# A gated grid convolution on one core: stores moved to SyncE's queue, ScalarE's row sum moved, head and tail reordered

## What was changed

All stores of x go from ScalarE's queue to SyncE's, which now issues everything from the fifth image's loads on in one fixed order: store of an image's first third, two loads, stores of its second and third thirds, one load. ScalarE's sum of the first row now stands ahead of a take that waits for TensorE. In the last image chunk 7 is seeded and taken by ScalarE instead of by VectorE. In the head the first piece of VectorE's left addition is cut in two, GpSimd copies the top row ahead of mending the columns (for every image), and stay_busy after the first statistics is called with 1 instead of 2.

```diff
--- before.py
+++ after.py
@@ -2,6 +2,7 @@
 import concourse.bass as bass
 from concourse import mybir
 from contextlib import ExitStack
+from itertools import islice
 
 IMAGES, CH, H, W = 32, 128, 96, 96
 GROUP = 4
@@ -66,6 +67,8 @@
         return range(CHUNKS) if t == LAST else (0, 1, 6, 2, 3, 7, 4, 5, 8)
 
     def kind(t, q):
+        if t == LAST and q == CHUNKS - 2:
+            return SEEDED
         return ADDED if t == LAST and q % KINDS == MIXED else q % KINDS
 
     def taken(t, q, by_dve):
@@ -248,12 +251,51 @@
                 sp.dma_start(x_third(0, j, 0, HPIX), x_dram[0, :, at:at + HPIX]).then_inc(first_half_in[j], 16)
                 sp.dma_start(x_third(0, j, HPIX, HPIX), x_dram[0, :, at + HPIX:at + TPIX]).then_inc(x_in[0][j], 16)
             sp.dma_start(params[:, :], params_dram).then_inc(params_in, 16)
-            for n in range(THIRDS, IMAGES * THIRDS):
+            def store(t, j):
+                for q in third_at(t, j):
+                    wait_taken(sp, t, q)
+                if t >= 2:
+                    wait_stored(sp, t - 2, j)
+                at = j * TPIX
+                sp.dma_start(out_dram[t, :, at:at + TPIX], x_third(t, 0, at, TPIX)).then_inc(out_stored[t % 2][j], 16)
+
+            def store_last(q):
+
+                wait_taken(sp, LAST, q)
+                if q == 6:
+                    wait_stored(sp, LAST - 2, 2)
+                sp.dma_start(out_dram[LAST, :, q * CPIX:(q + 1) * CPIX],
+                              x_chunk(LAST, q)).then_inc(out_stored[LAST % 2][2], 16)
+
+            for n in range(THIRDS, SLOTS * THIRDS):
                 load(n // THIRDS, n % THIRDS)
+            loads = ((n // THIRDS, n % THIRDS) for n in range(SLOTS * THIRDS, IMAGES * THIRDS))
+
+            def load_next(count):
+                for t, j in islice(loads, count):
+                    load(t, j)
+
+            for t in range(LAST):
+                store(t, 0)
+                if t:
+                    load_next(2)
+                store(t, 1)
+                store(t, 2)
+                load_next(1)
+            store(LAST, 0)
+            store(LAST, 1)
+            store_last(6)
+            store_last(7)
             for b in range(BANKS):
                 sp.wait_ge(last_banks_taken, b + 1)
                 at = PIX - CPIX + b * BANK
                 sp.dma_start(out_dram[LAST, :, at:at + BANK], x_third(LAST, 0, at, BANK)).then_inc(last_banks_stored, 16)
+            for j in range(THIRDS):
+                wait_stored(sp, LAST - 1, j)
+            wait_stored(sp, LAST, 0)
+            wait_stored(sp, LAST, 1)
+            wait_stored(sp, LAST + 2, 2)
+            sp.wait_ge(last_banks_stored, 16 * BANKS)
 
         @block.scalar
         def _(act):
@@ -337,22 +379,6 @@
                 act.wait_ge(chunk_mixed, t * CHUNKS + q + 1)
                 act.wait_ge(bias_ready, t + 1)
                 nc.scalar.activation(x_chunk(t, q), ps_chunk(q), ACT.Identity, bias=of(bias, t)).then_inc(act_took, 1)
-
-            def store(t, j):
-                for q in third_at(t, j):
-                    wait_taken(act, t, q)
-                if t >= 2:
-                    wait_stored(act, t - 2, j)
-                at = j * TPIX
-                act.dma_start(out_dram[t, :, at:at + TPIX], x_third(t, 0, at, TPIX)).then_inc(out_stored[t % 2][j], 16)
-
-            def store_last(q):
-
-                wait_taken(act, LAST, q)
-                if q == 6:
-                    wait_stored(act, LAST - 2, 2)
-                act.dma_start(out_dram[LAST, :, q * CPIX:(q + 1) * CPIX],
-                              x_chunk(LAST, q)).then_inc(out_stored[LAST % 2][2], 16)
 
             act.dma_start(mean_mix[:, :], mean_mix_dram).then_inc(mean_mix_in, 16)
             nc.scalar.preload_act_table_set("natural_log_exp_and_others")
@@ -376,19 +402,16 @@
                 take_bias(t)
                 if soon:
                     square(t + 1, 2)
-                if t:
-                    store(t - 1, 2)
                 take(t, 0)
                 seed(t, 3)
                 if soon:
                     square(t + 1, 3)
                     take(t, 2)
-                    take(t, 3)
                     if later:
                         sum_first_row(t + 2)
+                    take(t, 3)
                     seed(t, 6)
                     square(t + 1, 4)
-                    store(t, 0)
                     square(t + 1, 5)
                     take(t, 5)
                     take_moments(t + 1)
@@ -401,24 +424,15 @@
                     exp_gate(t + 1)
                     if later:
                         square(t + 2, 0)
-                    store(t, 1)
                     scale_weights(t + 1)
                     if later:
                         square(t + 2, 1)
                 else:
                     take(t, 3)
                     seed(t, 6)
-                    store(t, 0)
-                    store(t, 1)
+                    seed(t, 7)
                     take(t, 6)
-                    store_last(6)
-                    store_last(7)
-            for j in range(THIRDS):
-                wait_stored(act, LAST - 1, j)
-            wait_stored(act, LAST, 0)
-            wait_stored(act, LAST, 1)
-            wait_stored(act, LAST + 2, 2)
-            act.wait_ge(last_banks_stored, 16 * BANKS)
+                    take(t, 7)
 
         @block.gpsimd
         def _(pool):
@@ -472,16 +486,17 @@
 
             def fix_top(t):
                 s = s_rows(t, 0, 0, TROWS)
-                pool.wait_ge(lefts_added, 4 * t + 3)
+                pool.wait_ge(first_summed, t + 2)
+                nc.gpsimd.tensor_copy(s[:, 0, :], top[t % 2][:, 0, :]).then_inc(s_ready[0], 1)
+                pool.wait_ge(lefts_added, 4 * t + 4)
                 nc.gpsimd.tensor_tensor(s[:, 1:TROWS, 0:2], s[:, 1:TROWS, 0:2], edge[t % 2][:, 1:TROWS, :],
                                         ALU.add).then_inc(s_ready[0], 1)
-                nc.gpsimd.tensor_copy(s[:, 0, :], top[t % 2][:, 0, :]).then_inc(s_ready[0], 1)
-                pool.wait_ge(s_ready[0], S_STEPS[0] * t + 1)
+                pool.wait_ge(s_ready[0], S_STEPS[0] * t + 2)
                 nc.gpsimd.tensor_tensor(s[:, 1, :], s[:, 1, :], top[t % 2][:, 1, :], ALU.add).then_inc(s_ready[0], 1)
 
             def fix_middle(t):
                 s = s_rows(t, 1, 0, TROWS)
-                pool.wait_ge(lefts_added, 4 * t + 4)
+                pool.wait_ge(lefts_added, 4 * t + 5)
                 nc.gpsimd.tensor_tensor(s[:, :, 0:2], s[:, :, 0:2], edge[t % 2][:, TROWS:2 * TROWS, :],
                                         ALU.add).then_inc(s_ready[1], 1)
 
@@ -648,7 +663,8 @@
                 add_first(j, 0)
                 add_first(j, 1)
             sum_last_row(0)
-            start_top(0)
+            add_left(0, 0, 1, MIDDLE // 2)
+            add_left(0, 0, 1 + MIDDLE // 2, MIDDLE - 1 - MIDDLE // 2)
             take_var(0)
             take_dev(0)
             refine_rstd(0)
@@ -738,7 +754,7 @@
                 pe.wait_ge(w_ready, t + 1)
                 pe.wait_ge(s_ready[j], S_STEPS[j] * (t + 1))
                 if how == SEEDED:
-                    pe.wait_ge(seeded, t * 3 + q // KINDS + 2)
+                    pe.wait_ge(seeded, t * 3 + -(-q // KINDS) + 2)
                 elif t or q >= KINDS:
                     wait_taken(pe, *place_before(t, q))
                 if how == MIXED:
@@ -781,7 +797,7 @@
                 wait_x(pe, 0, j)
                 stay_busy(j, HPIX, THIRDS - j)
             mix_stats(0)
-            stay_busy(2, 0, 2)
+            stay_busy(2, 0, 1)
             pe.wait_ge(params_in, 16)
             mix_hidden(0)
             mix_gate(0)
```

## The computation

```python
# x: (32, 128, 96, 96)
def _gn(v, G=32, eps=1e-5):
    g = v.reshape(B_, G, C_ // G, H_, W_)
    m = jnp.mean(g, axis=(2, 3, 4), keepdims=True)
    s = jnp.var(g, axis=(2, 3, 4), keepdims=True)
    return ((g - m) / jnp.sqrt(s + eps)).reshape(v.shape)

def _L0_conv_ref(x, w_fc1, w_fc2, gcn_w, gcn_b):
    y = x.mean(axis=(2, 3))
    y = jax.nn.sigmoid(jax.nn.relu(y @ w_fc1.T) @ w_fc2.T)
    xg = x * y[:, :, None, None]
    src, dst = _grid_edges(h, w)            # down, right and self edges of the grid
    deg = jax.ops.segment_sum(ones, dst, num_segments=n)
    dinv = jnp.where(deg > 0, jax.lax.rsqrt(deg), 0.0)
    norm = dinv[src] * dinv[dst]
    xf = xg.reshape(b, c, n).transpose(0, 2, 1)
    xw = xf @ gcn_w
    agg = jax.vmap(lambda m: jax.ops.segment_sum(m, dst, num_segments=n))(xw[:, src, :] * norm[None, :, None])
    return (agg + gcn_b).transpose(0, 2, 1).reshape(b, c, h, w)

out = x + _L0_conv_ref(_gn(x), L0_conv_w_fc1, L0_conv_w_fc2, L0_conv_gcn_w, L0_conv_gcn_b)
```

## Baseline

| | |
|---|---|
| time, median of 3 runs | 725.87 us (724.58 to 725.93) |
| the profiled execution | 723.21 us, span 721.2 us, granted clock 0.997 |
| TensorE (PE) busy | 706.0 us, 98% |
| VectorE (DVE) busy | 699.6 us, 97% |
| ScalarE (ACT) busy | 661.2 us, 92% |
| GpSimd (POOL) busy | 360.9 us, 50% |
| DMA | 302.84 MB, mean 420 GB/s |
| queue of SyncE's loads, of ScalarE's stores | 49.1% and 49.7% of the 16 engines' span |
| chain that ended last | 93% on PE |

### One profiled run, no edit

The page is one execution under the profiler, slowest core; times in us unless marked ns, Lnnn a source line. Parts: engine busy times, 40 slices in busy tenths (PEclk is TensorE's granted clock), DMA queues, the critical chain, the costliest instruction groups (busy, mean ns, idle before and its releaser), DMA issues.

```text
span 721.2 us, 8042 instructions
## 1 busy us (share of the span) xinstructions
PE 706.0 (98%) x1806; PEld 320.9 (44%) x1806; DVE 699.6 (97%) x781; ACT 661.2 (92%) x1082; POOL 360.9 (50%) x549
## 2 busy tenths in 40 slices
PE   6999999999999999999999999999999999999996
PEld 2444444444444444444444444444444444444442
DVE  6999999999999999999999999999999999999995
ACT  6899999999999999999999999999999999999972
POOL 2645655445655445654446654446554446554460
PEclk9999999999999999999999999999999999999999
DMA  9999999999999999999999999999999999999958
GB/s 369 427 416 430 427 432 426 429 429 429 429 428 431 427 430 426 431 428 428 429 427 431 427 432 427 427 430 427 432 425 431 428 428 431 426 430 429 425 245 338
DMA packets 28990, 302.84 MB, mean 420 GB/s; under 512 B 3216, under 2 KB 3472, under 8 KB 4880
## 3 DMA queue, kind: packets, MB, share of 16 engines
q1 hardware_dynamic: 14832, 151.79, 49.7%
q10 hardware_dynamic: 14112, 150.54, 49.1%
HBM read 151.32 MB, written 150.99 MB: 419 GB/s over the span
## 4 chain that ended last, share of the span: by engine, by line
PE 93%; ACT 1%; issue 1%; DVE 0%; DVEq 0%; ACTq 0%
PE ps L751 68%; PE ps L756 22%; PE ps_mean L713 2%; ACT junk L279 1%; PE ps_gate L732 1%; PE ps_gate L720 0%; PE ps_gate L725 0%; ACT x_slots L339 0%; DVE x_slots L581 0%; DVE x_slots L589 0%; DVEq L77 0%; ACTq L347 0%; ACT row_junk L286 0%; ACT ps L334 0%; ACTq L210 0%
## 5 line engine op out<-in xcount | busy, mean ns | idle before, releaser
L751 PE MATMUL ps<-s_ring,w_scaled 128*128 128x512 f32 x1152 | 542.3, 599 | 0.3 <-issue 0.3
L751 PEld LDWEIGHTS ps<-s_ring,w_scaled 128*128 128x128 f32 x1152 | 211.6, 190 | 231.2 <-issue 230.1
L279 ACT ACTIVATE junk<-x_slots,shift 128x1536 bf16<-128x1536 f32 x192 | 300.5, 1565 | 4.6 <-DMA x_slots<-in_x 1.4
L339 ACT ACTIVATE x_slots<-ps,bias 128x1024 f32<-128x1024 f32 x189 | 208.1, 1102 | 14.8 <-PE ps L751 14.4
L560 DVE TENSOR_TENSOR s_ring<-s_ring,x_slots 128x1140 f32<-128x1140 f32 (+3 forms) x128 | 219.1, 1712 | 0.0
L533 DVE SCALAR_TENSOR_TENSOR s_ring<-x_slots 128x2976 f32<-128x2976 f32 (+1 forms) x62 | 204.6, 3300 | 0.5 <-POOL s_ring L480 0.5
L756 PE MATMUL ps<-x_slots,w_plus_eye 128*128 128x512 f32 x372 | 192.5, 599 | 0.0
L581 DVE SCALAR_TENSOR_TENSOR x_slots<-ps,bias,x_slots 128x1024 f32<-128x1024 f32 x98 | 125.1, 1276 | 3.5 <-PE ps L751 3.5
L485 POOL TENSOR_TENSOR s_ring<-s_ring,edge 128x64 f32<-128x64 f32 x32 | 11.8, 369 | 224.0 <-DVE s_ring L560 224.0
L431 POOL TENSOR_TENSOR stats<-x_slots 128x1 f32<-128x1 f32 x32 | 104.8, 3275 | 10.4 <-DMA x_slots<-in_x 10.4
L451 POOL TENSOR_SCALAR half_col<-x_slots 128x96 f32<-128x96 f32 x32 | 108.4, 3386 | 0.0
(11 more groups left out here) (59 smaller groups left out, 356.4 us busy)
## 6 DMA issues: line engine op xcount, KB each, us to landing
out<-x_slots ACTq DMA_DIRECT2D x95, 1536.0 KB, 20.4
x_slots<-in_x SPq DMA_DIRECT2D x93, 1536.0 KB, 15.0
x_slots<-in_x SPq DMA_DIRECT2D x5, 768.0 KB, 8.2
out<-x_slots ACTq DMA_DIRECT2D x2, 512.0 KB, 4.8
x_slots<-in_x SPq DMA_DIRECT2D x1, 576.0 KB, 3.9
out<-x_slots SPq DMA_DIRECT2D x2, 256.0 KB, 4.6
params<-in_params SPq DMA_DIRECT2D x1, 256.5 KB, 11.1
x_slots<-in_x SPq DMA_DIRECT2D x1, 192.0 KB, 2.7
```

The source lines that it names most:

```text
L279: nc.scalar.activation(junk[:, :], x_third(t, 0, h * HPIX, HPIX), ACT.Square, bias=of(shift, t), accum_out=stat(t, SQUARES + h)).then_inc( ...
L339: nc.scalar.activation(x_chunk(t, q), ps_chunk(q), ACT.Identity, bias=of(bias, t)).then_inc(act_took, 1)
L751: last = nc.tensor.matmul(bank, w_scaled[t % 2][:, :], s_third(t, j, pixel, BANK), start=how != SEEDED, stop=how != MIXED, skip_group_chec ...
```

## A guess before measuring

The prediction took TensorE to bound the body, with the DMA engines close behind. From 725.9 us it subtracted 0.6 us for the head and 0.2 us for the tail, giving 725.1 us, range 723.2 to 727.6 us.

## On the chip

New time over old: 1.0024, so close to no change.

The changed kernel takes 726.43 us (median of 22 runs, 726.08 to 728.36) against 725.2 us (median of 22 runs, 723.22 to 726.94) for the kernel before. The ratio of the times is 1.0024, with a 95% interval of 1.0017 to 1.003: slower by about 1.7 us (the two medians stand 1.2 us apart, the means of the same runs 1.6 us).

What follows compares the result with a forecast made beforehand.

Steps and rivals of the forecast that it cites:

- The body is bound by TensorE, and the stores' new place costs nothing: Body, 60 to 680 us: TensorE busy 618.54 of 620 us; stores on SyncE's queue remove no bytes, order keeps it filled.
- The queue is less dense than two: Loads and stores in one queue: at 419 GB/s bytes need 723 us, time about 729 us; slower overall had chance 0.18.
- ScalarE's row sum brings nothing that counts: Body: row sum moves into ScalarE's wait, but TensorE hardly waits for it; at most 1.5 us, none counted.
- The head's 0.6 us: Head: halved filler, worth up to 0.9 us on the gate's chain, and GpSimd's reordered chain; 0.6 us counted for both.
- The named risk, a low clock for the first chunks: Head: the shorter filler might leave the clock low for the first chunks; called a smaller risk, without size or own chance.
- The tail's 0.2 us: Tail: last two banks are taken after VectorE's whole chunk; with that chunk at ScalarE, 0.2 us gained.

## Afterwards

### Why the prediction was wrong

The main cause of the measured outcome, 1.0024 times the time before, is the one queue for loads and stores, with its fixed order of issue. With it the loads of the last images land 2 to 3.5 us later (668.0 to 668.9 us against 665.4 to 665.8 us for the last image's first third), ScalarE waits for them, and TensorE for ScalarE. With the stores of images 0 to 30 put back on ScalarE's queue and everything else left as changed, the ratio was 0.9983 (0.9974 to 0.9992); with everything as changed but 2% fewer bytes moved it was 0.9981 (0.9971 to 0.999). So the one queue costs about 0.4%, 3 us, in the changed kernel, and the rest of the change gains 0.2%. With the one queue alone in the kernel before, the ratio was 1.0011 (1.0002 to 1.0019). Queue and order were not tried apart.

**The body is bound by TensorE, and the stores' new place costs nothing: this step failed.** The prediction saw a body with TensorE busy 618.54 of 620 us and the DMA engines at a share of 1.01, and asked whether the one queue would run empty. It did not: the share stayed 1.01. What it did not ask is by how much each load is ahead of its reader. It saw 706 us of transfers in a span of 721.2 us, but the last image's first third has to be there some 55 us before the end. And an image's load and store, 9.44 MB, take 22.0 us at 429 GB/s (an estimate), while TensorE needed 21.76 us for an image: the transfers, not TensorE, were the slower of the two, and the lead of the loads shrank. In the profiled execution before, the first third of image 6 had landed 11.8 us ahead of its row sum and that of image 20 5.9 us; the last image's row sum began at 665.86 us on data that landed at 665.8 us. The later landings with one queue then meet no reserve: TensorE lost 3.28 us of the 80 us between 600 and 680 us, where it had lost 0.37 us. The usual execution of the kernel before is 2 us longer than that profiled one, and 2% fewer bytes did not shorten it (1.0005, 0.9996 to 1.0014), so there some lead was probably left, and the queue alone costs it less than the full delay.

**"The queue is less dense than two": the direction of this rival was right, its price too high.** The rival priced a fall of the rate from 429 to 419 GB/s at 729 us. From 60 to 600 us, before TensorE lost time, the rate was 427 GB/s against 429, and at 660 us the kernels with one queue and all bytes were 1.1 to 1.6 MB behind, which are 2.5 to 3.8 us of transfers. The loads show this in a way that the rival did not name. The average part of the last image's load landed at 662.4 us against 662.3 us, but a transfer is complete only with its last part, and one of the 16 came 4 us after the others (668.9 us against 665.0 us for the fifteenth). The load was not issued later (650.4 us against 651.2 us). The Trainium skill, "DMA: Bandwidth & Descriptors", section "Queues, rings and completion order", says that each pair of a queue and a DMA engine has a ring of its own. That leaves the parts of one transfer free to land apart, and the trace agrees, with parts of one load that land 8.5 us apart with one queue and 5.8 us with two. The same page of the Trainium skill, in the section "Rules for kernel authors", says that spreading DMAs over issuing engines does not help bandwidth. The mean landing agrees with that; the rate, 427 against 429 GB/s, nearly does; and yet in the changed kernel the second queue was worth 0.4% of the time. Why one part lags more behind with one queue, why slightly fewer bytes move, and whether the two are one thing, was not settled.

**"ScalarE's row sum brings nothing that counts": mis-sized in both directions.** The prediction counted nothing for the body. Where no load is late, the changed kernel takes 21.70 us for an image instead of 21.76 to 21.79 us, and the first 25 images after image 1 together are 1.7 us shorter. With only the queue changed the period stayed 21.76 us, and in the changed kernel with only the row sum put back it was again 21.76 us or slightly more, so the gain comes from the row sum in ScalarE's wait. The chain of waits shows the place, the matrix product that mixes the statistics, in an image from the middle of each run (start, duration, what; "issue" is idle time of TensorE; before, then after):

```profile
387.54 0.06 issue
387.60 0.36 PE ps_mean L713 x2
```

```profile
324.85 0.33 PE ps_mean L729 x2
```

But the faster body only meets its loads earlier, and the row sum, the reader that meets the late load, now stands ahead of a take. In the trace the squares start 2.73 us after a row sum that has waited, and 1.32 us with the take ahead of it. So with one queue the exchange seems to turn from a gain into a loss: with it undone the time was 1.0013 times that of before (1.0004 to 1.0023), against 1.0024 (1.0017 to 1.003), intervals that overlap. It fits that the queue alone, in the kernel before, costs only 0.11% (0.02 to 0.19%).

**The head's 0.6 us did not come.** Cutting the filler did free TensorE: it took up the gate's first product 0.15 us after pooled was there, against 0.87 us before. But from the first statistics' product to the first chunk it took 6.6 us in the changed kernel as in the kernel before (18.56 to 25.20 us, and 16.81 to 23.40 us); the eight profiled executions lie between 6.3 and 7.0 us, with no order by the kind of head. TensorE's next fillers ran at the lower level of its clock (two passes in 2.05 us) and GpSimd's chain ended only at 24.82 us. The named risk, a low clock for the first chunks, did come (four passes in 3.62 us against 1.96 us), but it does not explain the outcome: with the same head and 2% fewer bytes they took 3.51 us, and the kernel was faster than before (0.9981). Nor did the cut filler bring it, since with the filler back they took 3.34 us and the ratio was 1.0024 again. Where the last loads set the end, the head did not: in the four profiled kernels with one queue and all bytes the first chunk began at 23.5 to 25.2 us, and the span ended 55.2 or 56.6 us behind the landing of the last image's first third, according to the place of the row sum alone. Whether an earlier head would bring that landing forward is not shown.

**The tail's 0.2 us came, as 0.3 us, but by luck.** The prediction gave it to the last image's chunk 7, taken by ScalarE. From the last small product to the end it is 21.6 us in the changed kernel against 21.9 us. With only the queue changed, and the old kinds of chunks, it was 21.6 us too, so the gain is rather that of stores issued by SyncE, which the prediction counted at nothing, than of chunk 7's new kind.

### What to carry to other kernels

Where the compute engine and the DMA engines are both full, look for the load with the least time between its landing and its first reader, late in the span, and price every change by what it does to that gap. Compare also the time that an iteration's bytes take with the time that its computation takes: where the first is longer by 1%, each iteration eats some of the lead. A full DMA share and a rate within 0.5% do not say that transfers land as early: a transfer is there when its slowest part is, and here that part came some 3 us sooner with two queues than with one. Where loads are late, an operation that reads freshly loaded data is best placed behind work that does not need it, since a wait at its head holds up everything behind it; where they are early, as for most of the images here, it can fill a wait.

### What the runs showed of the hardware that was not expected

The 16 parts of one 1.5 MB load landed up to 8.5 us apart with loads and stores in one queue, and up to 5.8 us with a queue for each, while the mean landing of that load was 661.2 to 662.4 us in all six kernels that moved all bytes. With one queue 1.1 to 1.6 MB fewer had moved by 660 us, at the same DMA share of 1.01. The parts drift apart over the run: with one queue those of image 4's first third landed 2.2 to 3.0 us apart, with two 2.7 and 3.2 us. The landing of the first third of image 0 varied from 6.9 to 9.0 us over the eight profiled executions, though all of them issue the first loads alike (6.9, 7.0, 7.9, 8.8 and 9.0 us among those with the changed head), and with it the start of the first chunk (23.1 to 25.2 us). In the eight profiled executions the first four passes of chunk 0 took from 1.96 to 3.62 us, by how much of them fell into a stretch at the lower clock level (granted 0.50, 1.2 GHz); such a stretch stood near the head of every one of them.

GpSimd's copy of the top row, which the change moved ahead, took 1.65 us on average where it had taken 0.27 us, and GpSimd's busy time rose from 360.9 to 407.3 us. In the body the copy now runs beside VectorE's left addition and ends 0.12 us after it (an image of the changed kernel):

```profile
110.12 1.73 DVE L575 TENSOR_TENSOR s_ring<-s_ring,x_slots 128x1520 f32<-128x1520 f32 x1
110.25 1.72 POOL L490 COPY s_ring<-top 128x96 f32<-128x96 f32 x1
```

It cost no time that the runs show: in the same image of the kernel before GpSimd sat idle for 1.85 us waiting for that addition, and the one-queue kernels with the old and with the new place of the copy, both with the old place of the row sum, took 1.0011 and 1.0013 times the time before.
